# Early scores on tile 0 alone, tile 1's norm and transposes behind its placing, and a rearranged end of the last experts

### Which function is being tuned?

```python
x = x + layernorm(attn(layernorm(x)))      # 16 heads of 16, causal, softmax, projection W2 with bias b2
x = x + layernorm(ffn(layernorm(x)))
# attn
y = einsum('bse,ef->bsf', x, W1) + b1      # q, k, v
w = softmax(mask(einsum('bhqd,bhkd->bhqk', q, k) / sqrt(dk)))
out = einsum('bse,ef->bsf', (w @ v).reshape(B, S, E), W2) + b2
# ffn: 16 experts, the 8 best of a token are combined, and one shared expert
scores = sigmoid(x @ gate_w.T); _, inds = top_k(scores + expert_bias, 8)
combine = onehot(inds) * selected / selected.sum() * 2.826
h = silu(x @ w_gate[e].T) * (x @ w_up[e].T)
y = sum_e combine[e] * (h @ w_down[e].T) + shared_expert(x)
```

### What does the change do?

The first section of the list of each engine now makes q and k of tile 0 alone and places it; tile 1's transposes come behind that. w1 and the placing matrices are loaded ahead of tile 1's x. The q and k products of tile 1, all of v and tile 1's placing become steps behind first scores. The load of group 1's stacks waits for the maxima rows of half 0, and the first expert's weights wait for the first gathered sums. W2's rounding moves to later steps, the constants go from VectorE to ScalarE, and the last six fills of GpSimd stand behind the first maxima. At the end, for the two pairs ahead of the last, ScalarE scales and GpSimd adds the last two of four blocks; the last pair's down products go block by block into banks of their own, its hidden chunks are handed on one by one, each block's statistics follow its accumulation, and the last block takes its norm and residual on VectorE alone.

```diff
-QK_FIRST = 2 * NT
-V_FIRST = NBLK // 2 // NT
+QK_FIRST = 2
+QK_STORED = 2 * NT
 PLACES = PAIRS + HG
-PLACE_BANKS = (2, 3, 4, 5)
+PLACE_BANKS = (2, 3, 6, 7)
...
-    PRODUCTS_BEHIND = (2, 6, 15, 18, 22, 26)
...
-    TO_MAXIMA, ROUND_TRIP = (3, 5, 3), (6, 14)
+    BEHIND = {3: [("qk", 2)], 5: [("qk", 3)], 11: [("v", 0)], 12: [("v", 1)], 17: [("qk", 4)], 21: [("qk", 5)],
+              25: [("qk", 6)], 29: [("qk", 7)], 33: [("v", 2)], 36: [("v", 3)]}
+    for i in range(PLACES):
+        BEHIND.setdefault(7 + i // 2, []).append(("place", PLACES + i))
+
+
+    TO_MAXIMA, ROUND_TRIP = (1, 5, 3), (6, 14)
...
-                sp.dma_start(x[:, 1], x_in[TILE:2 * TILE, :].rearrange("(s p) d -> p s d", p=P)).then_inc(s_x[2], 16)
                 for c in range(KC):
                     sp.dma_start(w1s[:, c], w1_in[:, c]).then_inc(s_w1[c], 16)
                 sp.dma_start(place_stage, place_in.rearrange("p a m -> p (a m)")).then_inc(s_place, 16)
+                sp.dma_start(x[:, 1], x_in[TILE:2 * TILE, :].rearrange("(s p) d -> p s d", p=P)).then_inc(s_x[2], 16)
...
                 for n in range(QK_FIRST):
                     store_qk(n)
-                load_stacks(1)
...
                     if step.kind == "qk" and step.args[0] == len(QK_ORDER) - 1:
-                        rows_placed(sp, 0)
                         load_stacks(2)
...
+                    if step.kind == "negate" and step.args[0] == 0:
+                        rows_placed(sp, 0)
+                        load_stacks(1)
                     if step.kind == "negate" and step.args[0] == 1:
                         rows_placed(sp, 1)
                         load_stacks(3)
+                    if step.kind == "negate" and step.args[0] == 3:
+                        sp.wait_ge(s_sum, 16)
                         sp.wait_ge(s_set, 5)
                         load_expert(0)
...
# GpSimd
-                fill(FILLS * (NG - 1) - filled)
+                fill(FILLS * (NG - 2) - filled)
...
+                    if step.kind == "negate" and step.args[0] == 0:
+                        fill(FILLS)
...
+                        if n in BESIDE:
+                            pool.wait_ge(s_acc, accumulated(LAST - 3))
+                            for s in range(FIRST_BESIDE, SUB):
+                                pool.wait_ge(s_scaled, by_others(n - 1) + s - FIRST_BESIDE + 1)
+                                pool.tensor_tensor(y[:, t, s], y[:, t, s], beside(n, s), ALU.add).then_inc(s_beside, 1)
...
# VectorE
                 x_moments(0)
-                x_moments(1)
                 split_w1(0)
...
                 split_qk(0, ps[:, 2])
+                x_moments(1)
+                split_qk(1, ps[:, 3])
+                for m in range(1, PLACES, 2):
+                    place_one(m, ps[:, PLACE_BANKS[m % len(PLACE_BANKS)]])
                 split_x(1)
-                split_qk(1, ps[:, 3])
...
+                def gate_last(n):
+                    gate_chunk(n, 0)
+                    low_chunk(n, 0)
+                    gate_chunk(n, 1)
+                    accumulate_one(n - 1, 0)
+                    low_chunk(n, 1)
...
+                    for s in range(FIRST_BESIDE if n in BESIDE else SUB):
+                        if (n, s) != (LAST - 1, 0):
+                            accumulate_one(n, s)
+                        if n == LAST:
+                            last_moments(t, n, s)
...
-                        if n == 2:
+                        if n == 4:
                             dve.wait_ge(s_w2h, 2)
...
+                        s, direct = SUB - 1, es_[0][:, 1, 0]
+                        dve.wait_ge(n_y.power, n_y.pieces * (t + 1))
+                        dve.scalar_tensor_tensor(direct, y[:, t, s], n_y.rs[:, t, s:s + 1], x[:, t, s],
+                                                 ALU.mult, ALU.add).then_inc(s_direct, 1)
...
# TensorE
                 qk_product(0, ps[:, 2], first_chunks)
+                qk_product(1, ps[:, 3])
+                pe.wait_ge(s_placer, 1)
+                for m in range(PLACES):
+                    if m >= len(PLACE_BANKS):
+                        placed_by(m - len(PLACE_BANKS))
+                    place_one(m, ps[:, PLACE_BANKS[m % len(PLACE_BANKS)]])
                 transposes(1, n_x, ps_x[1], s_xT)
-                qk_product(1, ps[:, 3])
-                v_product(0, ps[:, 6])
-                v_product(1, po)
-                pe.wait_ge(s_xl, 2 * KC)
-                qk_product(2, ps[:, 0])
-                qk_product(3, ps[:, 1])
-                pe.wait_ge(s_placer, 1)
-                place_stacks(0)
-                place_stacks(1)
...
+                    products_of(0, 0)
+                    products_of(1, 0)
+                    pe.wait_ge(s_hl, KC * n + 2)
+                    products_of(0, 1).then_inc(s_yp, 1)
+                    products_of(1, 1).then_inc(s_yp, 1)
+                    for s in (2, 3):
+                        products_of(s, 0)
+                        products_of(s, 1).then_inc(s_yp, 1)
```

More of the change, by code:

```diff
@@ L170, in attention_schedule @@
     steps, due = [], []
-    users = {RING - 1: (0, "v", 0)}
+    users = {bank: (3, "x", 1) for bank in (4, 5)}
     count = {}
@@ L227, in attention_schedule @@
         unit("first", *f)
-        if done in others:
-            unit(*others[done])
+        for other in BEHIND.get(done, ()):
+            unit(*other)
         if done + 1 == first_count(n):
@@ L502, in build, with beside, accumulated, by_others @@
         s_ob = [sem(f"out_done{t}") for t in range(NT)]
+        s_scaled, s_beside, s_direct = sem("down_scaled"), sem("accumulated_beside"), sem("normed_with_x")
         def y_banks(n):
             return ORDER[n][1] if n < NT * WBUF else n % 2
+        LAST = len(ORDER) - 1
+        BESIDE = (LAST - 2, LAST - 1)
+        FIRST_BESIDE = SUB // 2
+        def beside(n, s):
+            return es_[n % STAGES][:, 0, s - FIRST_BESIDE]
+        def accumulated(n):
+            return SUB * (n + 1) - (SUB - FIRST_BESIDE) * sum(m <= n for m in BESIDE)
+        def by_others(n):
+            return (SUB - FIRST_BESIDE) * sum(m <= n for m in BESIDE)
+        def ps_down(n, s):
+            return ps[:, s, 0:D] if n == LAST else ps_y(n)[:, s]
+        def down_ready(n, s):
+            return SUB * n + (s + 1 if n == LAST else with_bank(s))
         def banks_before(n):
@@ L750, in _ @@
                     if step.kind == "finish" and step.args[0] == 0:
-                        for s in range(SUB):
-                            pool.wait_ge(n_y.done, s + 1)
-                            pool.tensor_tensor(x[:, 0, s], x[:, 0, s], xn[:, s], ALU.add).then_inc(s_ob[0], 1)
+                        for s in range(3):
+                            residual_one(s)
             @block.vector
@@ L791, in copy_v, with place_one @@
                     last.then_inc(s_vc, 1)
[L793 to L804, removed]
+                def place_one(m, src):
+                    to = places()[m % PLACES]
+                    dst = placed(m // PLACES, *to)
+                    dve.wait_ge(s_pl, m + 1)
+                    if to[0]:
+                        one_rows = bc[:, 4 + to[1] % 2:5 + to[1] % 2]
+                        last = dve.tensor_scalar(dst, src, one_rows, None, ALU.add)
+                    else:
+                        last = dve.tensor_copy(dst, src)
+                    last.then_inc(s_pd, 1)
                 split_x(0)
@@ L871, in gate @@
-                    for k in range(KC):
[L872 to L881, removed]
+                        gate_chunk(n, k)
@@ new lines, in gate, with last_moments @@
+                    for k in range(KC):
+                        low_chunk(n, k)
+                def gate_last(n):
[4 more added lines that the diff above has]
+                    low_chunk(n, 1)
+                def last_moments(t, n, s):
+                    if n in BESIDE and s >= FIRST_BESIDE:
+                        dve.wait_ge(s_beside, by_others(n - 1) + s - FIRST_BESIDE + 1)
+                    else:
+                        dve.wait_ge(s_acc, accumulated(n - 1) + s + 1)
+                    dve.bn_stats(n_y.st[:, t, s], y[:, t, s]).then_inc(n_y.stats, 1)
+                    if s % 2:
+                        n_y.join_piece(dve, t, s // 2)
@@ new lines, in accumulate_one @@
+                def accumulate_one(n, s):
+                    w, t = ORDER[n]
+                    dve.wait_ge(s_yp, down_ready(n, s))
+                    if w == 0:
+                        dve.tensor_copy(y[:, t, s], ps_down(n, s)).then_inc(s_acc, 1)
+                    else:
+                        dve.wait_ge(s_acc, accumulated(uses(n)[-1]))
+                        if s >= FIRST_BESIDE:
+                            after(dve, s_beside, by_others(uses(n)[-1]))
+                        dve.scalar_tensor_tensor(y[:, t, s], ps_down(n, s), combine[:, t, s, w - 1:w], y[:, t, s],
+                                                 ALU.mult, ALU.add).then_inc(s_acc, 1)
@@ L900, in accumulate @@
```

(104 more changed lines are left out.)

100 lines of the change are left out of this document (51 added, 49 removed).

### Where does the old version spend its time?

The page is one execution under the profiler, slowest core; times in us unless marked ns, Lnnn a source line. Parts: engine busy times, 40 slices in busy tenths (PEclk is TensorE's granted clock), DMA queues, the critical chain, the costliest instruction groups (busy, mean ns, idle before and its releaser), DMA issues.

```text
span 520.9 us, 7796 instructions; the slowest of 8 cores (516.4 to 520.9 us)
## 1 busy us (share of the span) xinstructions
PE 489.3 (94%) x2922; PEld 385.7 (74%) x2922; DVE 359.4 (69%) x739; ACT 201.1 (39%) x366; POOL 190.1 (37%) x219
## 2 busy tenths in 40 slices
PE   7898997998999799999999999999999999999993
PEld 3776764766657454698788888888888888888882
DVE  3688983589966955368578757666666666575776
ACT  3641255654553579423232222322232323223233
POOL 7984020332330422204009845523553255410013
PEclk9898999999999999999999999999999999999997
DMA  7266662022000103000001321011201110000002
GB/s 204 99 148 197 171 123 79 4 65 64 2 4 1 44 22 100 25 1 0 2 1 62 107 76 61 1 62 62 60 2 60 62 62 0 2 0 1 1 0 81
DMA packets 15100, 27.57 MB, mean 53 GB/s; under 512 B 5868, under 2 KB 8568, under 8 KB 15064
## 3 DMA queue, kind: packets, MB, share of 16 engines
q1 hardware_dynamic: 13704, 26.87, 17.9%
q0 software_dynamic: 1152, 0.20, 0.5%
q10 hardware_dynamic: 208, 0.02, 0.0%
HBM read 21.53 MB, written 5.24 MB: 51 GB/s over the span
## 4 chain that ended last, share of the span: by engine, by line
PE 76%; DVE 13%; DMA 4%; ACT 3%; issue 2%; POOL 1%; SPq 1%; ACTq 0%; POOLq 0%; DVEq 0%
PE banks L295 60%; PE banks L1207 8%; DVE max L966 7%; PE banks L1310 5%; DMA w_stage<-in_w 2%; DMA sums<-attn_raw 2%; PE banks L1211 1%; ACT probs L1101 1%; PE banks L1180 1%; PE banks L1153 1%; DVE k_stack L848 0%; PE banks L1232 0%; DVE qk_lo L780 0%; POOL q_stack L559 0%; DVE attn_raw L860 0%
## 5 line engine op out<-in xcount | busy, mean ns | idle before, releaser
L295 PE MATMUL banks<-xT_hi,k_stack 128*128 128x512 f32 x544 | 176.6, 396 | 0.9 <-issue 0.8
L295 PEld LDWEIGHTS banks<-xT_hi,k_stack 128*128 128x128 f32 x544 | 102.3, 188 | 24.6 <-issue 1.6
L295 PE MATMUL banks<-xT_lo,k_stack 128*128 128x512 f32 x272 | 107.5, 395 | 0.0
L966 DVE TENSOR_REDUCE max<-banks 128x1 f32<-128x512 f32 (+3 forms) x160 | 92.5, 627 | 21.2 <-PE banks L1207 10.7
L1101 ACT ACTIVATE probs<-banks 128x512 f32<-128x512 f32 (+2 forms) x160 | 81.9, 560 | 62.4 <-PE banks L1211 40.4
L295 PEld LDWEIGHTS banks<-k_stack 128*128 128x128 f32 x816 | 101.9, 190 | 4.3 <-DVE k_stack L873 0.9
L295 PE MATMUL banks<-k_stack 128*128 128x256 f32 x816 | 103.2, 283 | 0.8 <-DVE k_stack L873 0.7
L1125 ACT ACTIVATE probs<-banks 128x512 f32<-128x512 f32 x68 | 40.8, 599 | 162.5 <-PE banks L295 162.4
L867 DVE SCALAR_TENSOR_TENSOR probs<-probs,banks 128x512 f32<-128x512 f32 x68 | 46.7, 687 | 79.6 <-ACT probs L1125 79.5
L720 POOL TENSOR_TENSOR k_stack<-w_stage,one 128x512 fp32r<-128x512 f32 x39 | 45.1, 1156 | 114.3 <-PE banks L295 114.3
L1207 PE MATMUL banks<-q_stack,k_stack 128*128 128x256 f32 (+2 forms) x224 | 63.1, 351 | 4.2 <-DVE max L966 4.1
(11 more groups left out here) (122 smaller groups left out, 439.5 us busy)
## 6 DMA issues: line engine op xcount, KB each, us to landing
w_stage<-in_w SPq DMA_DIRECT2D x17, 768.0 KB, 4.3
qk_scratch<-qk_hi SPq DMA_DIRECT2D x8, 256.0 KB, 2.4
qk_scratch<-qk_lo SPq DMA_DIRECT2D x8, 256.0 KB, 3.1
q_stack<-qk_scratch SPq DMA_DIRECT2D x12, 128.0 KB, 2.9
k_stack<-qk_scratch SPq DMA_DIRECT2D x6, 256.0 KB, 5.7
out<-x SPq DMA_DIRECT2D x4, 256.0 KB, 2.2
w_stage<-in_w SPq DMA_DIRECT2D x2, 384.0 KB, 9.7
w_stage<-in_place SPq DMA_DIRECT2D x1, 768.0 KB, 11.4
```

Source lines behind the costliest of these rows:

```text
L295: last = pe.matmul(out, a(c), b(c), start=(c == 0 and n == 0), stop=(c == chunks - 1 and n == 2))
L966: dve.tensor_reduce(m[:, par[0]:par[-1] + 1, pr, i % SUB], heads(step, par, 0, span[1] - span[0]), AX.X, ALU.max).then_inc(s_mx, 1)
```

### How long did it take before?

| | |
|---|---|
| median of 3 runs | 524.54 us (522.28 to 524.65) |
| profiled execution | 522.71 us, span of its slowest core 520.9 us |
| spans of the eight cores | 516.4 to 520.9 us |
| TensorE (PE) busy | 489.3 us, 94% |
| VectorE (DVE) busy | 359.4 us, 69% |
| ScalarE (ACT) busy | 201.1 us, 39% |
| GpSimd (POOL) busy | 190.1 us, 37% |

### What was predicted before the run?

The prediction took VectorE to bound the early scores and TensorE to be full from about 225 us. Its terms, 4.2 + 2 + 2.5 - 1.5 = 7.2 us faster, gave 517.3 us, range 511.5 to 523.0.

### Faster or slower?

Run time went up by 0.59%.

The changed kernel takes 526.0 us (median; 525.2 to 527.04), the kernel before 522.76 us in the same runs: ratio 1.0059, 95% interval 1.0045 to 1.0073. It is slower by some 3.1 us; 517.3 us had been forecast. Some executions of several of these kernels are slow, with the cores of one die at a lower clock; the medians here count all executions, the ratios only the others. The profiled execution took 525.25 us, the span of its slowest core 523.4 us, and the spans of the eight cores go from 519.7 to 523.4 us. TensorE is busy for 491.0 us, VectorE for 355.8 us.

A forecast was written before the change was run, and what follows sets the result against it.

The forecast's parts named there:

- VectorE bounds the early scores: Early scores, 44 to 64 us: VectorE was taken as the bound, busy 18.75 of 20.00 us.
- TensorE is full from 225 us on, so what is won ahead of it comes through: From about 225 us to the last expert: TensorE full and unchanged, so gains ahead of it should come through.
- 10.5 us leave the front of TensorE's order: Ahead of the first scores: tile 1's transposes 1.71, product matmuls 6.0 and placing matmuls 2.8 us leave TensorE's front.
- VectorE gets 6.3 us back among the maxima, 4.2 us stay: Early maxima: VectorE takes on 6.3 us of placings, splits and copies, leaving 4.2 us of the 10.5 us.
- The shorter wait for the first sums is worth 2 us: The 7.91 us wait for the sums: first expert's weights now wait for them, counted as 2 us won.
- 1.5 us are given back at the third or fourth half: Scores: stacks of groups 1 and 2 load later, TensorE may stand at the third or fourth half, costing 1.5 us.
- the strongest way to slower: Later q and k products delay group 2's load, TensorE stands some 9 us, 526.5 us; chance of slower 0.07.
- The new end is worth 2.5 us: Tail: block-by-block accumulation and statistics, and a last block skipping ScalarE, shorten the 5.5 us end by an estimated 2.5 us.

### Why was the prediction wrong?

The forecast was 7.2 us faster (517.3 us); measured was 0.59% slower, 526.0 us. The step that failed is the deduction for the later loads of the stacks, 1.5 us in the forecast and 4.6 us in the traces, together with the price of W2's rounding, which had no term; the gains set against them came out too large as well.

**The main cause** is the order of the bulk transfers in the head, and with it a bound that the forecast did not see: the DMA engines. The change lets the load of the second group's stacks (the q and k of four heads, which come back from DRAM) wait for the maxima rows of the first half, a half being one group of heads and one tile of queries. It leaves at 42.5 us instead of 31.7 us, the DMA engines are 13 to 21% busy from 35 to 45 us where they had been 77 to 97% busy, and the bytes that did not go there fill the engines from 45 to 75 us. The load of the third group of heads comes at the end of that, and TensorE stands still for it for 3.7 to 5.8 us on every core; in the kernel before no core did. Between the last maxima of the third half and those of the fourth, 4.6 us are lost (medians of the cores). With 2 MB of late stores left out, and the load of the third group leaving at 53.2 to 55.4 us, the wait vanished on every core and the time was 519.4 us. With only that load's wait for the stores taken away, so that it left at the same time (53.4 to 55.9 us) with all the bytes still to move, it landed at 74.4 us on the slowest core and the time stayed at 526.6 us. With the second group's load put back in its old place in the queue the kernel took 524.15 us, where the kernel before took 523.28 us in the same runs: 1.001 of it instead of 1.0059, 2.6 us won. The load then left at 36.1 to 37.9 us, and of the 4.6 us only 0.2 us were still lost, but the second half ended 2.6 us later than in the changed kernel.

The Trainium skill, page "DMA: Bandwidth & Descriptors", section "Issuing engines are not separate DMA queues", says that transfers started by the sync, scalar and GpSimd engines run on the same 16 DMA engines and interleave. The traces agree: with the second group's load in its old place, the first half's maxima rows of 4 KB, which GpSimd issues, took 3.6 to 5.2 us to land beside that bulk load of the SP queue. They took 1.7 to 1.8 us where no bulk load ran, in the changed kernel. TensorE waited 0.4 to 3.7 us for such rows in the first case and not at all in the second.

Step by step:

- *VectorE bounds the early scores.* It does up to the third half: 18.78 us busy of 20 us from 44 to 64 us. Then the transfers bound, which the sum had only as a deduction.
- *TensorE is full from 225 us on, so what is won ahead of it comes through.* This held, for a loss: TensorE is busy for 273.80 of the 275 us from 225 to 500 us in both kernels.
- *10.5 us leave the front of TensorE's order.* The first maxima came 7.4 us earlier (26.96 us ahead of 34.36 us, on the slowest cores). Tile 1's norm stands on ScalarE from 20.00 to 22.08 us in front of tile 0's placing, and tile 1's transposes (0.89 us at 24.22 us) still stand ahead of the scores. The forecast had taken these transposes out and had no term for the norm.
- *VectorE gets 6.3 us back among the maxima, 4.2 us stay.* The lead was 3.4 us at the last maxima of the first half and 2.4 us at those of the third. The direction was right, and the 4.2 us were too many by 1.8 us.
- *The shorter wait for the first sums is worth 2 us.* It gave nothing in the traces. The reciprocal of the sums began at 82.97 us instead of 84.59 us, but the matmul that spreads the inverses began at 90.48 us instead of 89.69 us: by then TensorE was late, as it had stood for the third group's load.
- *1.5 us are given back at the third or fourth half.* This is the term that failed: 4.6 us, at the fourth half. The forecast had named a longer wait for the third group's load as the strongest way to slower, with 526.5 us, and it had the wait and the load right. That the time came so near is luck: it priced the wait at 9 us, where 3.7 to 5.8 us was measured, and counted on gains that did not come. It also laid the delay to the later q and k products. With these moved 4 to 7 scores forward they were ready 3.7 us earlier, but the last store landed at 61.3 us instead of 61.8 us, and the kernel took 525.46 us, within the noise of the changed one.
- *Left out of the sum:* the rounding of W2 went from 72.5 us to 108.5 us, into a stretch in which VectorE is busy for 19.40 of 20 us. Moved one half earlier, 1.8 us came back (524.46 us), and the time from the fifth half's last maxima to the sixth's was 24.0 us instead of 25.4 us.
- *Also left out:* a second fall of TensorE's clock near 180 us, on five of eight cores, which the last section shows. It costs 0.97 us on a core that has it; no core of the kernel before has it.
- *The new end is worth 2.5 us.* The new end alone, on the old head, was 1.6 us faster (521.85 us, ratio 0.9969, interval 0.9957 to 0.9982).

By the traces, in us: 2.4 ahead at the third half, 4.6 lost at the fourth, 1.3 more by the sixth, some 1.0 for the second fall of the clock, and 1.6 won at the end make 2.9 slower, against the measured 3.1. By the runs: the end gives 1.6 us, so the head costs 4.7 us; 2.6 us of these go with the place of the second group's load and 1.8 us with W2's rounding. With both put back the kernel took 522.18 us (0.9984, interval 0.9965 to 1.0002), no better than the new end alone. So the early start of the scores gave nothing in either order of the transfers. With the rows first, TensorE waits for the bulk load. With the load first, it waits for the rows: in the kernel with both put back for 1.5 to 2.7 us on five of eight cores during the second half, which ends at 63.6 us instead of 61.0 us. That these waits are all of this loss is not shown, as the half ended late on the three other cores too (62.0 to 63.8 us).

Two things stay open. One is why 2 MB less won 6.9 us, more than the 4.6 us lost at the fourth half: without the stores that half ended 6.0 us ahead of the changed kernel's, so the transfers had delayed more than the one wait shows, but no run takes that apart, and the kernel before was not run without these stores. The other is the rate: with the third group's load freed of the stores the DMA engines were full and yet moved 185 GB/s from 60 to 75 us, where 219 GB/s had been moved from 45 to 60 us in the changed kernel. A lower rate may lengthen the wait too.

### What carries over to other kernels?

When a start is pulled forward, ask what the transfers do in the time that is won: read the DMA share of each stretch, and look for an idle stretch ahead of a full one. A wait that lets a small, urgent transfer go ahead of a bulk load is paid for with the bytes that the engines could have moved meanwhile. In this case issuing the next load some 7 us earlier did not help, as the engines were full. Work that is moved to make room has a price where it lands: read that stretch's gaps, not the kernel's average.

### What did the runs show of the hardware?

TensorE's granted clock fell twice in the changed kernel. The first fall stands behind the wait for the third group's load: on the slowest core TensorE stood still from 67.5 to 72.6 us, and from 72 to 78 us the granted clock was 0.50, the lower of its two levels of 1.2 and 2.4 GHz. The first scores behind the wait were slow: 0.77 us for two matmuls at 72.62 us, where two of the same took 0.40 us at 60.91 us.

A second fall stands later, without so long a wait. From 180 to 190 us, the changed kernel, then the kernel before:

```profile
180.00:190.00 10.00, 9.89 (x51) 5.14 (x51) 8.11 (x16) 5.25 (x10) 3.27 (x9) 0.83 0.25 80
```

```profile
180.00:190.00 10.00, 9.88 (x63) 5.95 (x64) 8.18 (x32) 6.68 (x14) 3.17 (x9) 1.00 0.26 82
```

In the chain the eight products with v took 1.87 us at 180.57 us in the changed kernel and 0.99 us at 182.81 us in the kernel before. Ahead of it, from 170 to 180 us, TensorE was busy for 7.23 us and 6.97 us, with four gaps of 0.4 to 0.8 us in each kernel: nearly the same, and yet only one fell. From 170 to 190 us the granted clock is 0.91 on the mean on five of eight cores of the changed kernel and 1.00 on all cores of the kernel before; in the kernel without the late stores it is 0.91 on four, and that kernel is fast all the same.

The price of this second fall is the same everywhere. From the last maxima of the sixth half (some 127 us) to the first tanh of the experts (some 215 us), the 72 cores of the nine kernels take one of two times: 88.42 to 88.51 us on the 23 whose granted clock fell from 170 to 190 us, and 87.43 to 87.55 us on the 49 others. The means differ by 0.97 us, which is what one such fall costs. What decides whether a core has it was not tried.
